# A decoder's elementwise work dealt out anew: powers on GpSimd for reciprocals, clears on VectorE, penalty copies by transfers

**Profile.** One profiled execution on the slowest core, in us unless ns is written; L12 is line 12 of the kernel. 1 busy time (PEld: TensorE's weight loads), 2 busy tenths in 40 slices (PEclk: granted clock), 3 DMA queues, 4 the chain that ended last, 5 costly groups with the idle time before them and its releaser, 6 DMA issues.

```text
span 165.6 us, 3213 instructions; the slowest of 8 cores (165.2 to 165.6 us)
## 1 busy us (share of the span) xinstructions
PE 138.9 (84%) x1016; PEld 91.2 (55%) x1016; DVE 127.0 (77%) x431; ACT 112.4 (68%) x295; POOL 62.5 (38%) x101
## 2 busy tenths in 40 slices
PE   0087997999999999999999999988867288849973
PEld 0076763574734544555588688876645144426862
DVE  1629999999989677507284755468999999999991
ACT  3454889577784754685888799999757385636441
POOL 6115667501160000003833611134262546757920
PEclk9999999999999999999999999999999957995999
DMA  4998000000000000000000000000000000000003
GB/s 86 274 257 291 11 2 4 4 0 1 4 4 3 1 4 4 6 4 0 4 0 0 4 2 0 0 4 2 0 0 0 0 0 4 2 0 0 2 0 127
DMA packets 3024, 4.60 MB, mean 28 GB/s; under 512 B 1024, under 2 KB 2208, under 8 KB 3008
## 3 DMA queue, kind: packets, MB, share of 16 engines
q1 hardware_dynamic: 3008, 4.40, 9.4%
HBM read 3.80 MB, written 0.52 MB: 26 GB/s over the span
## 4 chain that ended last, share of the span: by engine, by line
PE 62%; DVE 21%; ACT 6%; POOL 4%; issue 4%; DMA 2%; POOLq 1%; DVEq 0%; ACTq 0%
PE bank L803 5%; PE bank L626 5%; PE bank L641 5%; PE bank L622 5%; PE bank L686 4%; PE bank L602 4%; PE bank L494 4%; PE bank L598 4%; DVE wide L1065 3%; PE bank L477 3%; DVE n_st L246 2%; POOL k_own L330 2%; PE bank L486 2%; PE bank L748 2%; DVE bias_pen L326 2%
## 5 line engine op out<-in xcount | busy, mean ns | idle before, releaser
L262 POOL TENSOR_TENSOR n_rs<-n_ve,neg_half 128x2 f32<-128x2 f32 x28 | 20.2, 726 | 72.0 <-DVE n_ve L257 68.2
L1271 ACT ACTIVATE probs<-bank 120x512 f32<-120x512 f32 x32 | 17.5, 607 | 10.9 <-PE bank L626 10.9
L990 DVE TENSOR_REDUCE nm<-bank 128x4 f32<-128x480 f32 x32 | 19.3, 647 | 2.6 <-PE bank L602 2.6
L272 ACT ACTIVATE xn<-x,n_nb,n_rs 128x128 f32<-128x128 f32 x40 | 17.7, 498 | 3.0 <-DVE n_nb L266 2.8
L803 PE MATMUL bank<-guT,xT 128*128 128x352 f32 x32 | 14.3, 600 | 1.9 <-ACT xT L1196 1.9
L1196 ACT COPY xT<-bank 128x256 f32<-128x256 f32 x24 | 8.9, 376 | 8.4 <-PE bank L477 8.3
L246 DVE BATCH_NORM_STATS2 n_st<-x 128x6 f32<-128x128 f32 x48 | 11.4, 279 | 0.3
L803 PEld LDWEIGHTS bank<-guT,xT 128*128 128x128 f32 x32 | 7.5, 250 | 6.4 <-issue 3.0
L626 PE MATMUL bank<-q_own,kT 32*128 32x512 f32 x64 | 9.1, 640 | 0.0
L1426 POOL TENSOR_TENSOR x<-x,all_rows 128x256 f32<-128x256 f32 x12 | 8.9, 757 | 0.2 <-DVE xn L279 0.2
L641 PEld LDWEIGHTS bank<-probs,vbd 120*32 120x32 f32 x256 | 6.5, 109 | 4.1 <-issue 2.5
(11 more groups left out here) (214 smaller groups left out, 388.5 us busy)
## 6 DMA issues: line engine op xcount, KB each, us to landing
...
```

Source lines behind the costliest of these rows:

```text
L262: pool.tensor_tensor(self.rs[:, g, :], self.ve[:, g, :], self.half[:], ALU.pow).then_inc(self.rstd_ready, 1)
L272: last = act.activation(out[:, b, :], x[:, b, :], ACT.Identity, bias=self.nb[:, g, b:b + 1], scale=self.rs[:, g, b:b + 1])
L990: dve.tensor_reduce(nm[:, g, b, HPG * i:HPG * (i + 1)], banks.of["peak", u][:, 0:HPG * LC].rearrange("p (h k) -> p h k", h=HPG), AX.X, ALU ...
L1271: act.activation(probs[:, j % 2, 4 * i:4 * i + 4, :].rearrange("p h q -> p (h q)"), banks.of["score", u][0:LC, :], ACT.Exp, scale=float(HD ...
```

**Starting point.**

- median of 3 executions: 167.51 us (167.39 to 167.64)
- the profiled execution, slowest core: 167.4 us
- its span: 165.6 us (all cores 165.2 to 165.6)
- mean granted clock of TensorE: 0.969 on seven cores, 0.978 on one
- busy: PE: 138.9 us (84%)
- busy: DVE: 127.0 us (77%)
- busy: ScalarE (ACT): 112.4 us (68%)
- busy: POOL: 62.5 us (38%)
- chain that ended last: PE / DVE / ACT / POOL: 62% / 21% / 6% / 4%

**Reference program.**

```python
# layer 0, cross attention: Q, K, V are x @ w.T + b, in 16 heads of 8
scores = einsum('bhqd,bhkd->bhqk', Q, K) / sqrt(HD)
scores = where(mask == 0, -1e9, scores)
out = einsum('bhqk,bhkd->bhqd', softmax(scores), V) @ w_o.T + b_o

# layer 1, linear attention
Q = elu(audio @ Wq.T + bq) + 1.0
K = elu(video @ Wk.T + bk) + 1.0
V = video @ Wv.T + bv
num = Q * ... (K^T V)          # per sequence
den = Q * sum(K) + 1e-6        # per feature
out = layernorm((num / den) @ Wo.T + bo) * gamma + beta
```

**Patch.**

- Linear attention's reciprocals are made by POOL, as `den ** -1` with a 128x256 tile of -1.0, in place of a DVE reciprocal.
- DVE clears four of the eight buffers of values, three of them as its first steps; POOL clears the other four.
- The biases are split in two steps on all 128 partitions, where a 0/-1 column (`peel`) takes the bf16 high part away on some partitions; PE reads the high half of each f32 by a stride. The five steps on one partition and the three transfers go away, as does the clear of `parts`; `ones` is now non-zero on three partitions only.
- One room of penalties is filled by a DVE copy, and the three others by transfers from it within SBUF, 512 KB each.
- The lists of all engines are in new orders.

```diff
+def high(ap):
+    return ap.bitcast(BF16).rearrange("p (n h) -> p n h", h=2)[:, :, 1]
...
+    minus_one, inverted = sb("minus_one", [P, W]), sem("inverted")
...
-                    pe.matmul(out[:, b * P:(b + 1) * P], ones[:], parts[:, 0:P], start=True, stop=False)
+                    pe.matmul(out[:, b * P:(b + 1) * P], ones[:], high(parts[:, 0:P]), start=True, stop=False)
...
+            def value_clears(i):
+                own.mark(dve.memset(vbd[:, i, :], 0.0), "value_clears", i)
...
-            def pen_room(r):
+            def pen_room():
                 dve.wait_ge(penT_ready, 1)
-                dve.tensor_copy(bias_pen[:, r], penT[:].unsqueeze(1).broadcast_to([P, NH, P])).then_inc(pen_spread, 1)
+                dve.tensor_copy(bias_pen[:, ROOMS - 1], penT[:].unsqueeze(1).broadcast_to([P, NH, P])).then_inc(pen_spread, 1)
...
             def split_biases(k):
-                both = w["all_rows"][0:1, at:at + len(SPLIT) * P]
+                both = w["all_rows"][:, at:at + len(SPLIT) * P]
                 if k == 0:
                     dve.wait_ge(rows_loaded, 16)
-                    dve.memset(ones[:], 1.0)
-                    step = dve.tensor_copy(part[:, 0, :], both)
+                    dve.wait_ge(first_loaded, 16)
+                    own.mark(dve.scalar_tensor_tensor(rest[:], high(both), w["peel"][:, 0:1], both, ALU.mult, ALU.add),
+                             "biases")
                 else:
-                    dve.wait_ge(*own.done("biases", k - 1))
-                    if k % 2 == 0:
-                        step = dve.tensor_copy(part[:, k // 2, :], rest[:])
-                    else:
-                        step = dve.tensor_tensor(rest[:], both if k == 1 else rest[:], part[:, k // 2, :], ALU.subtract)
-                own.mark(step, "biases", k)
+                    dve.wait_ge(*own.done("biases"))
+                    dve.scalar_tensor_tensor(parts[:], high(rest[:]), w["peel"][:, 1:2], rest[:], ALU.mult,
+                                             ALU.add).then_inc(biases_split, 1)
...
-            def reciprocals(g):
-                dve.wait_ge(den_ready, g + 1)
-                own.mark(dve.reciprocal(wide[:, g, 2], wide[:, g, 1]), "reciprocals", g)
-
             def ratios(g):
-                dve.wait_ge(*own.done("reciprocals", g))
+                dve.wait_ge(inverted, g + 1)
                 dve.wait_ge(num_made, g + 1)
                 dve.tensor_tensor(wide[:, g, 3], bank("num", g), wide[:, g, 2], ALU.mult).then_inc(aT_ready, 1)
...
+            def reciprocals(g):
+                if g == 0:
+                    pool.wait_ge(half_set, 4)
+                pool.wait_ge(den_ready, g + 1)
+                pool.tensor_tensor(wide[:, g, 2], wide[:, g, 1], minus_one[:], ALU.pow).then_inc(inverted, 1)
...
+            def copy_room(r):
+                sp.wait_ge(pen_spread, 1)
+                sp.dma_start(bias_pen[:, r], bias_pen[:, ROOMS - 1]).then_inc(room_copied[r], 16)
+
             def place_shifts(g, b):
                 j = GB * g + b
                 sp.wait_ge(nT_ready, g + 1)
-                if j == 0:
-                    sp.wait_ge(pen_spread, ROOMS)
+                if j < ROOMS - 1:
+                    sp.wait_ge(room_copied[j], 16)
+                elif j == ROOMS - 1:
+                    for r in range(ROOMS - 1):
+                        sp.wait_ge(room_copied[r], 16)
...
-            def place_parts():
-                sp.wait_ge(*own.done("biases", 4))
-                sp.wait_ge(*pool_own.done("parts_zeros"))
-                for i in range(3):
-                    sp.dma_start(parts[i:i + 1, :], part[:, i, :]).then_inc(parts_placed, 16)
```

More of the change, by code:

```diff
@@ L65 @@
         taps_sum@0 taps_spectrum@1 spectra.0@2 spectra.1@3 turn0.0@4 turn0.1@5 inverse.0@6 gates.0@7 gates.1@0
[L66 to L89, removed]
-    "vector": """
[L91 to L128, removed]
@@ new lines @@
+        inverse.1@1 mixes.0@2 keys.0@4 mixes.1@5 finals.0@3 rank_product@7 pen_turn@6 finals.1@0 any_rows@1
+        keys.1@2 spectra.2@4 spectra.3@5 turn1.0@3 turn0.2@6 turn0.3@1 queries.0@0 gates.2@4 peaks.00@3610
+        inverse.2@4 peaks.01@2753 mixes.2@6 turn1.1@4 inverse.3@1 queries.1@0 finals.2@6 mixes.3@4 gates.3@2
+        peaks.10@1706 peaks.11@4253 turn_shifts.0@1 values.0@7 turn1.2@0 values.1@1 finals.3@6 values.2@0
+        values.3@4 queries.2@7 scores.00@1265 peaks.20@3047 turn_shifts.1@1 weigh.00@2 turn1.3@6 peaks.21@5302
@@ new lines @@
+        scores.01@1467 queries.3@5 turn_raw.00@3 kv_rows.0@0 turn_on.00@2 scores.10@1436 peaks.30@5027
+        turn_shifts.2@1 weigh.01@4 weigh.10@3 peaks.31@6150 scores.11@4273 turn_raw.01@6 kv_rows.1@1
+        turn_on.01@5 scores.20@0462 turn_shifts.3@5 weigh.11@7 turn_raw.10@3 project.0@1 scores.21@0457
+        weigh.20@6 turn_raw.11@2 scores.30@1304 weigh.21@5 scores.31@6721 turn_on.10@3 turn_raw.20@0
+        turn_on.11@5 turn_raw.21@4 weigh.30@6 turn2.0@7 project.1@3 turn_on.20@5 turn_on.21@0 weigh.31@4
@@ new lines @@
+        turn_raw.30@2 project.2@1 turn_raw.31@6 ffn_hidden.0@5370 turn_on.30@4 turn_on.31@1 turn2.1@2
+        kv_sums.0@6 project.3@5 ffn_hidden.1@3741 lows.0@2 lows.1@0 turn2.2@5 ffn_out.0@3 ffn_out.1@7
+        ffn_hidden.2@4120 turn2.3@6 lows.2@5 ffn_hidden.3@3741 turn3.0@2 ffn_out.2@0 turn3.1@6 turn_weight.0@5
+        turn_weight.1@3 features.0@7 lows.3@2 features.1@4 ffn_out.3@0 feature_rows.0@1 energies.0@6
+        energies.1@5 turn3.2@7 kv_sums.1@2 turn_weight.2@4 feature_rows.1@0 turn_e.0@6 kv_rows.2@1 self_out.0@6
@@ new lines @@
+        turn3.3@0 turn_e.1@5 features.2@7 features.3@6 self_out.1@0 energies.2@2 energies.3@5 feature_rows.2@7
+        turn4.0@1 turn_e.2@6 feature_rows.3@0 lin_queries.0@2 self_out.2@7 turn4.1@1 turn_e.3@6 lin_queries.1@5
+        kv_sums.2@7 kv_rows.3@2 numerators.0@0 self_out.3@1 turn4.2@6 lin_out.0@5 kv_sums.3@2 turn_weight.3@0
+        turn_weight.4@3 turn_weight.5@4 lin_queries.2@7 numerators.1@6 lin_out.1@1 numerators.2@7 turn4.3@0
+        turn_weight.6@3 turn_weight.7@5 lin_queries.3@6 lin_out.2@0 turn_weight.8@4 numerators.3@2 lin_out.3@7
@@ new lines @@
+        turn5.0@6 gate_up.00@13 gate_up.01@54 turn5.1@0 gate_up.10@26 gate_up.11@71 turn5.2@3 gate_up.20@04
+        gate_up.21@52 turn_hidden.00@6 turn_hidden.01@3 turn5.3@1 gate_up.30@70 down.0@4 gate_up.31@62
+        turn_hidden.10@5 turn_hidden.11@3 down.1@1 turn_hidden.20@0 turn_hidden.21@7 down.2@5 turn_hidden.30@2
+        turn_hidden.31@6 down.3@3""",
+    "vector": """
+        value_clears.4 value_clears.5 value_clears.6 phases.0 phases.1 phases.2 exponents phases.3 phases.4
+        stats0.0 phases.5 phases.6 phases.7 moments0.0 guard0.0 state_weights oscillations shift0.0 stats0.1
+        moments0.1 guard0.1 shift0.1 stats0.2 products.0 y_cos.0 products.1 y_cos.1 stats0.3 moments0.2
+        split_biases.0 moments0.3 masks.0 masks.1 guard0.2 guard0.3 gating.0 masks.2 masks.3 masks.4 shift0.2
+        add0.0 gating.1 stats1.0 shift0.3 moments1.0 w_peaks.0 w_peaks.1 guard1.0 split_biases.1 pen_copy
+        shift1.0 any_copy add0.1 products.2 stats1.1 y_cos.2 query_bias.0 moments1.1 w_scales.0 guard1.1
+        value_clears.7 products.3 shift1.1 peak.000 peak.001 y_cos.3 w_inverses.0 pen_room peak.002 peak.003
+        peak.010 gating.2 peak.011 query_bias.1 add0.2 stats1.2 peak.012 peak.013 gating.3 shifts.0 moments1.2
+        shift_rests.0 guard1.2 peak.100 peak.101 shift1.2 w_peaks.2 peak.102 w_scales.1 w_scales.2 peak.103
+        peak.110 peak.111 w_inverses.1 add0.3 peak.112 peak.113 stats1.3 query_bias.2 shifts.1 moments1.3
+        guard1.3 shift1.3 shift_rests.1 peak.200 peak.201 w_adding.0 w_adding.1 w_inverses.2 peak.202 peak.203
+        w_taking.0 peak.210 peak.211 peak.212 peak.213 invert_sums.00 normalize.00 query_bias.3 shifts.2
+        w_taking.1 shift_rests.2 query_own.20 query_own.21 query_own.22 peak.300 peak.301 peak.302 peak.303
+        w_adding.2 key_features.0 peak.310 peak.311 peak.312 peak.313 shifts.3 invert_sums.01 normalize.01
+        query_own.23 query_own.30 shift_rests.3 invert_sums.10 query_own.31 query_own.32 query_own.33 add1.0
+        normalize.10 stats2.0 moments2.0 invert_sums.11 guard2.0 apply2.0 normalize.11 w_taking.2 invert_sums.20
+        invert_sums.21 key_features.1 normalize.20 normalize.21 add1.1 stats2.1 moments2.1 guard2.1 add1.2
+        invert_sums.30 invert_sums.31 normalize.30 normalize.31 apply2.1 stats2.2 moments2.2 guard2.2 add1.3
+        stats2.3 moments2.3 guard2.3 apply2.2 apply2.3 add2.0 add2.1 stats3.0 moments3.0 guard3.0 stats3.1
+        moments3.1 guard3.1 shift3.0 shift3.1 add2.2 stats3.2 moments3.2 guard3.2 shift3.2 add2.3 stats3.3
+        moments3.3 guard3.3 energy_max.0 shift3.3 energy_max.1 invert.0 self_add.0 stats4.0 moments4.0 invert.1
+        guard4.0 shift4.0 self_add.1 energy_max.2 stats4.1 moments4.1 guard4.1 energy_max.3 shift4.1 invert.2
```

(126 more changed lines are left out.)

**Predicted.** The prediction took VectorE (DVE) to set the pace in linear attention, and TensorE to be nearly full for 70 us from 27 us. It summed 167.5 - 2.7 - 0.5 = 164.3 us, range 161.3 to 167.9 us.

**Outcome.** New time over old: 1.9425, so slower.

The changed kernel takes 325.54 us (325.50 to 325.58, 4 executions) against 167.56 us (167.39 to 167.64, 4 executions) of the kernel before: 1.9425 times as long, 95% interval 1.9401 to 1.9449. It is 158.0 us slower. Some executions fall in a slower state of the chip, in which cores of one die are granted a lower TensorE clock; they are left out of the times given here.

A forecast was written before the change was run, and what follows sets the result against it.

The forecast's parts named there:

- DVE sets the pace in linear attention: Linear attention: DVE runs almost without a break from 115.6 to 131.5 us; three reciprocals hold 4.9 us of that chain.
- the forecast gain of 2.7 us: Linear attention: of the 4.9 us of reciprocals, 2.7 us counted as gained, clock regained in the next stage included.
- A power of 256 columns costs 1.2 to 2 us: POOL in linear attention: with a fixed excess one power costs at least 1.16 us; 1.2 to 2 us taken as estimate.
- The strongest way to slower: POOL powers: excess paid per column, 0.27 us each, about 69 us a power, kernel near 430 us; slower in general 0.22.
- The range and the chances: Whole kernel: 161.3 to 167.9 us; chances 0.72 for faster, 0.06 for the same, 0.22 for slower.
- The milder form: POOL powers in linear attention: 8 us each, the kernel still ending near 180 us; no chance of its own.
- POOL has gaps in linear attention: Linear attention: POOL has gaps of one to three microseconds, but the reciprocal standard deviations queue behind the powers.
- Half a microsecond is gained before 27 us: Before 27 us, ahead of TensorE's nearly full 70 us: fewer DVE penalty copies and changed bias steps save 0.5 us.
- What is gained in linear attention stays gained: Behind linear attention: the 2.7 us gain includes clock regained in the next stage; new orders elsewhere count as zero.

**Why the prediction was wrong.**

**The main cause of the outcome is the price of a power on POOL.** One `ALU.pow` on 128x256 takes 41.28 us; the DVE reciprocal that it replaces takes 1.65 us of the chain. Four of them follow one another on POOL, starting at 113.9, 155.8, 198.5 and 242.1 us, and make 165 us; each ratio and output product waits for its power. With a product in the place of the power, and nothing else changed, the kernel took 169.7 us in place of 325.5 us. With the powers alone put into the kernel before, it took 328.0 us.

- *DVE sets the pace in linear attention, and taking the reciprocals off it frees its chain.* The mechanism is borne out, for a cheap step. In the stretch from the first reciprocal to the last DVE was busy for all of 15.8 us. In the changed kernel with a product of 0.77 us on POOL in the place of each power, DVE was busy for 10.0 of the stretch's 13.0 us, and the last output product started 2.4 us earlier. That 2.8 us lie so near the forecast gain of 2.7 us is luck: the forecast was for powers of 1.2 to 2 us and counted the clock in the next stage with it.
- *A power of 256 columns costs 1.2 to 2 us.* This is the step that failed. It took the 0.726 us of a power of two columns as a fixed part and gave the other 254 columns the 1.7 ns of a product. The changed kernel with its powers cut to other widths gave 10.74, 20.78, 30.99 and 41.24 us for 64, 128, 192 and 256 columns, about 159 ns a column, 94 times the price of a product's column. Of the 0.72 us at two columns, 2 x 0.159 = 0.32 us was such work and 0.40 us fixed.
- *The strongest way to slower: 0.27 us a column, 69 us a power, a kernel near 430 us.* The right mechanism, with the fixed part too small: it charged all of the excess over a product (0.19 us) to two columns. With 0.159 us it is 41 us. A single width can't separate a fixed part from a price per column; it only bounds the price, here between 1.7 and 270 ns. The range and the chances stood on the lower end of that bound, although nothing read from the trace before spoke for it. The milder form, 8 us a power with an end near 180 us, is a little low by its own sum: four times 8 in place of the stretch of 15.8 us ends near 184 us.
- *POOL has gaps in linear attention that take the powers in.* The gaps were one to three microseconds, as read. They are of no use for steps of 41 us.
- *Half a microsecond is gained before 27 us, by fewer penalty copies and bias steps on DVE.* No. The first product for the maxima of the scores starts at 26.85 us against 26.82 us, and linear attention is reached at the same 113.9 us. DVE did less between 27 and 97 us (48.1 us busy in place of 51.0 us), but TensorE is busy in 69.4 and 69.6 of the same 70 us, so it bought nothing. The two stretches, before and then after (length, busy time of PE, PEld, DVE, ACT and POOL with their instructions, granted clock, DMA share, GB/s):

```profile
27.00:97.00 70.00, 69.36 (x648) 39.97 (x647) 51.01 (x153) 50.02 (x126) 19.49 (x35) 1.00 0.01 3
27.00:97.00 70.00, 69.55 (x652) 40.70 (x650) 48.06 (x149) 50.54 (x126) 18.77 (x34) 1.00 0.07 25
```

- *What is gained in linear attention stays gained, with the clock, and the new orders elsewhere count as zero.* Not here. With the product in place of the power, the kernel gives back more than the 2.8 us behind linear attention (41.9 us in place of 35.8 us on its slowest core) and ends at 169.7 us. So even a power at a product's price, all else as changed, would not have brought 164.3 us. On every core at least 3.0 us are lost there, on two of them at a granted clock of 0.91, above the kernel before; that part is not the clock. The slowest core loses 3 us more, at 0.80 in place of 0.86. Whether the 3 us on all cores come from the new orders in the last stage, or from work that waits there for something other than the reciprocals, stays open. It is about 2 us of the 158.

In the changed kernel itself the clock adds a little to the loss. TensorE stands idle for some 38 us at a time, its granted clock over the powers is 0.54, mostly the level of 1.2 GHz, and a 128x128 product takes 0.42 us in place of 0.28 us. Behind the last power the slowest core takes 40.4 us, 4.6 us more than before, at a granted clock of 0.78 against 0.86; two other cores are like it. The five others take 37.5 to 38.3 us at 0.85 to 0.86, about the clock of the kernel before. So some 2 to 3 of the 4.6 us go with the clock, and about 2 don't.

The Trainium skill, "GPSIMD Engine Reference", section "2.1 Instruction dispatch", states that on this engine the microcode of a `tensor_tensor` is an ordinary loop in C++, without the DVE's hardware stream. The runs fit that: with the same operands the time depends on the operation, 0.77 us for a product and 41.28 us for a power. Its section "4.1 Engine selection" sends elementwise work to VectorE, as about twice as fast for operations of two inputs. The traces agree roughly for a product of 128x256, 0.42 us on DVE and 0.62 to 0.77 us on POOL. For the inversion the ratio is 24, 41.28 against 1.74 us.
